# Query stacks kept as whole rows in scratch and read back in one transfer

**Profiler page.** The page is one execution under the profiler, slowest core; times in us unless marked ns, Lnnn a source line. Parts: engine busy times, 40 slices in busy tenths (PEclk is TensorE's granted clock), DMA queues, the critical chain, the costliest instruction groups (busy, mean ns, idle before and its releaser), DMA issues. The chain is left out here.

```text
span 768.6 us, 14809 instructions; the slowest of 8 cores (758.6 to 768.6 us)
## 1 busy us (share of the span) xinstructions
PE 672.9 (88%) x5440; PEld 585.1 (76%) x5440; DVE 489.6 (64%) x1267; ACT 418.1 (54%) x856; POOL 95.6 (12%) x141
## 2 busy tenths in 40 slices
PE   0468889888999799999999996879899899899996
PEld 0466778777777688988888896868678887787886
DVE  2537586678777566777787664384665546768653
ACT  1226667453656565555556562354676466557763
POOL 3211200124110100000000001031002112211020
PEclk9999899999999879999999999669999999999999
DMA  7597756778852034333333003875500666858100
GB/s 187 162 259 226 230 167 146 196 185 240 243 192 80 19 133 165 91 115 113 96 118 120 33 1 117 242 232 180 205 2 1 175 139 190 277 180 259 58 1 25
DMA packets 90103, 111.48 MB, mean 145 GB/s; under 512 B 65528, under 2 KB 82288, under 8 KB 84464
## 3 DMA queue, kind: packets, MB, share of 16 engines
q1 hardware_dynamic: 89072, 108.77, 48.0%
q10 hardware_dynamic: 960, 1.77, 0.9%
HBM read 80.34 MB, written 30.95 MB: 145 GB/s over the span
## 5 line engine op out<-in xcount | busy, mean ns | idle before, releaser
L1450 PE MATMUL psum<-kS,qS 128*112 128x376 f32 (+1 forms) x384 | 113.2, 368 | 17.3 <-DMA kS<-k_scratch 3.8
L1476 PE MATMUL psum<-qS,kS 128*125 128x224 f32 (+1 forms) x448 | 92.2, 310 | 10.3 <-ACT qS L1095 3.1
L1476 PEld LDWEIGHTS psum<-qS,kS 128*125 128x125 f32 (+1 forms) x448 | 72.9, 198 | 24.3 <-ACT L0P L1082 5.8
L1450 PEld LDWEIGHTS psum<-kS,qS 128*112 128x112 f32 x384 | 60.4, 187 | 38.4 <-DVE L2mx L1220 12.0
L1220 DVE TENSOR_REDUCE L2mx<-psum 112x1 f32<-112x375 f32 x128 | 66.1, 544 | 35.2 <-PE psum L1450 33.3
L1082 ACT ACTIVATE L2P<-psum 125x448 f32<-125x448 f32 (+1 forms) x112 | 57.0, 544 | 27.9 <-PE psum L1476 22.5
L1082 ACT ACTIVATE L0P<-psum 125x448 f32<-125x448 f32 (+1 forms) x112 | 58.3, 544 | 25.4 <-PE psum L1482 15.9
L1644 ACT ACTIVATE MOEhH<-MOEhf 128x448 fp32r<-128x448 f32 x72 | 41.1, 573 | 52.8 <-PE psum L199 51.0
L1770 DVE TENSOR_TENSOR MOEhL<-MOEhf,MOEhH 128x448 fp32r<-128x448 f32 x72 | 44.3, 620 | 31.5 <-ACT MOEhH L1644 30.5
L1216 DVE CUSTOM_DVE_ANT_0 L0junk<-psum,L0mb 112x112 f32<-112x112 f32 (+1 forms) x128 | 47.1, 407 | 15.4 <-PE psum L1450 14.7
L1635 ACT ACTIVATE MOEhf<-psum 128x448 f32<-128x448 f32 x72 | 38.2, 542 | 20.3 <-PE psum L199 15.7
(11 more groups left out here) (309 smaller groups left out, 1871.0 us busy)
## 6 DMA issues: line engine op xcount, KB each, us to landing
kS<-k_scratch SPq DMA_DIRECT2D x16, 1504.0 KB, 8.1
qS<-q_scratch SPq DMA_DIRECT2D x48, 224.0 KB, 5.4
w1f<-ffn_w_dram SPq DMA_DIRECT2D x9, 1024.0 KB, 9.2
w2f<-ffn_w_dram SPq DMA_DIRECT2D x9, 1024.0 KB, 6.3
k_scratch<-w2Hodd SPq DMA_DIRECT2D x24, 376.0 KB, 3.7
k_scratch<-w2Lodd SPq DMA_DIRECT2D x24, 376.0 KB, 4.4
attn_w<-attn_w_dram SPq DMA_DIRECT2D x5, 1024.0 KB, 7.0
ctx<-ctxT_dram SPq DMA_DIRECT2D x12, 375.0 KB
```

The lines of the kernel that those rows point to most:

```text
L1450: ins = pe.matmul(PS[0:S, 2 + k % 2, n * y.KP:(n + 1) * y.KP], qS[:, un.par, h // 2, h % 2, :], kS[:, un.par, h // 2, 0:y.KP], start=n == ...
L1476: ins = pe.matmul(PS[0:y.KS, k % 2, 2 * S * n:2 * S * (n + 1)], kS[:, un.par, j, kt * y.KS:(kt + 1) * y.KS], qS[:, un.par, j, :, :], start ...
```

**Timings so far.**

| what | before |
|---|---|
| median of 3 executions | 775.37 us (774.33 to 777.71) |
| profiled execution: its own time | 770.58 us |
| profiled execution: span of the slowest core | 768.6 us |
| TensorE matmul busy | 672.9 us (88%) |
| VectorE busy | 489.6 us (64%) |
| ScalarE busy | 418.1 us (54%) |
| main DMA queue, share of 16 engines | 48.0% |
| DMA packets, of them under 512 bytes | 90103, 65528 |
| bytes moved | 111.48 MB |

**Reference program.**

```
q = (norm(x) @ Wq + bq).reshape(B, 112, 16, 16)
k = (src @ Wk + bk).reshape(B, T, 16, 16)
v = (src @ Wv + bv).reshape(B, T, 16, 16)
scores = einsum('bqhd,bkhd->bhqk', q, k) / 4
out = einsum('bhqk,bkhd->bqhd', softmax(scores), v)
x = x + out.reshape(B, 112, 256) @ Wo + bo
```

**Modification.** The scratch of the queries holds, for each partition of the stack, all 8 x 2 x 112 values of its row, zeros included. The parts are written into the half that belongs to the partition's head. One transfer then reads the stack back, where two transfers of 64 partitions wrote only their own halves of `qS`. At the start the whole scratch is filled with zeros from the zeroed `qS`, where a small tile of zeros filled only the 16 rows that come ahead of the parts; GpSimd's memset of `qS` is moved up for it.

```diff
+def own_half(scratch):
+
+    size = 64 * H * S
+    halves = scratch.rearrange("(b x) -> b x", b=2)[:, 0:size]
+    return halves.rearrange("b (a r j n s) -> b a r j n s", a=4, r=16, n=2, s=S)[:, :, :, :, 0]
+
+def whole_rows(scratch):
+
+    return scratch[0:128 * H * S].rearrange("(p j n s) -> p j n s", p=128, n=2, s=S)
...
-            sp.wait_ge(*sg.at("zeros_set", 0))
+            sp.wait_ge(*sg.at("stack_zero", 0))
             for par in range(2):
-                for b in range(2):
-                    sp.dma_start(t["q_scratch"][par, b, 0:16].rearrange("r j s -> (r j) s"), zeros[:, :])\
-                        .then_inc(sg["q_zeroed"], 16)
+                sp.dma_start(whole_rows(t["q_scratch"][par]), m["qS"][:, par, :, :, :].bitcast(F32)).then_inc(sg["q_zeroed"], 16)
             sp.wait_ge(*sg.at("q_zeroed", 0))
...
+            pool.memset(m["qS"][:, :, :, :, :].bitcast(F32), 0.0).then_inc(sg["stack_zero"], 1)
             for part in (m["cH"], m["cL"]):
                 pool.memset(part[:, :, SC:SCP].bitcast(F32), 0.0).then_inc(sg["pads"], 1)
             pool.memset(m["power"][:, :], -0.5).then_inc(sg["power_set"], 1)
-            pool.memset(zeros[:, :], 0.0).then_inc(sg["zeros_set"], 1)
             pool.iota(m["iota"][:, :], pattern=[[1, E]], base=0, channel_multiplier=0,
                       allow_small_or_imprecise_dtypes=True)
-            pool.memset(m["qS"][:, :, :, :, :].bitcast(F32), 0.0).then_inc(sg["stack_zero"], 1)
...
                     rows = t["k_scratch"][un.par].rearrange("(b a r) j s -> b a r j s", b=2, a=4)\
-                        if st == "KD" else t["q_scratch"][un.par].rearrange("b (a r) j s -> b a r j s", a=4)
+                        if st == "KD" else own_half(t["q_scratch"][un.par])
...
-                    for b in range(2):
-                        sp.dma_start(qS[64 * b:64 * b + 64, un.par, :, b, :].bitcast(F32), t["q_scratch"][un.par, b])\
-                          .then_inc(sg[f"q_stacked{un.par}"], 16)
+                    sp.dma_start(qS[:, un.par, :, :, :].bitcast(F32), whole_rows(t["q_scratch"][un.par]))\
+                      .then_inc(sg[f"q_stacked{un.par}"], 16)
...
-    t["q_scratch"] = nc.dram_tensor("q_scratch", (2, 2, 64, H // 2, S), F32, kind="Internal").ap()
+    t["q_scratch"] = nc.dram_tensor("q_scratch", (2, 2 * (64 * H * S + S)), F32, kind="Internal").ap()
```

More of the change, by code:

```diff
@@ L359, in prepare @@
         tern = sb("tern", [128, 4, C, D])
-        zeros = sb("zeros", [128, S])
         sg.phase(power_set=1, quart_set=1, w_in0=16, w_in1=16, w_in2=16, w_in3=16, const_in=16 * 4, late_in=16 * 2, x_in=16,
                  x_stats=B, x_moments=B, root_step=2, ones_set=2, absum_set=4, gsum_psum=2, gamma_set=2, scale_set=1,
-                 geps_set=4, below=4, ternary=4, q_gain=1, c_hi=1, c_lo=1, zeros_set=1,
-                 q_zeroed=16 * 4, k_masked=16 * 4, ctx_in0=16, ctx_in1=16, stack_zero=1, pads=2, nm_zero=1,
+                 geps_set=4, below=4, ternary=4, q_gain=1, c_hi=1, c_lo=1,
+                 q_zeroed=16 * 2, k_masked=16 * 4, ctx_in0=16, ctx_in1=16, stack_zero=1, pads=2, nm_zero=1,
                  masks_cast=3)
@@ L697, in raised_by @@
              av_psum=4, av_sb=2, t1_psum=1, rden=1, o_norm=1, ot_psum=1, ot_sb=1, ot_lo=1, o_psum=1)
-    for name, copies in (("k_kept", 3), ("k_stacked", 1), ("q_kept", 3), ("q_stacked", 2)):
+    for name, copies in (("k_kept", 3), ("k_stacked", 1), ("q_kept", 3), ("q_stacked", 1)):
         n[f"{name}{un.par}"] = 16 * copies
```

**Forecast.** The prediction took TensorE, busy for 88% of the span, to bound the kernel. From 775.4 us it took off 4 us for the read-backs and added 2 us for the start: about 773.5 us, range 766 to 780.

**Effect.** The kernel now needs 0.99% more time.

The changed kernel takes 783.8 us (median of 8 executions), the kernel before 775.3 us (median of 8). The ratio is 1.0099 with a 95% interval of 1.0066 to 1.0132: slower by 7.7 us (5.1 to 10.2), worked out as 775.3 times the ratio less one. Disturbed executions are in the medians and left out of the ratio. The profiled executions lie further apart: the mean span of the 8 cores is 763.3 us before and 774.7 us after. Averaged over all executions that count for the ratios (of the kernel before the 22 that ran beside the experiments, of the changed kernel 6) the mean span is 763.5 us before and 772.5 us after, which is 9.0 us more. By this measure the profiled execution of the changed kernel is the longest of its six.

What follows compares the result with a forecast made beforehand.

Steps and rivals of the forecast that it cites:

- 4 us won with the read-backs: Query-stack read-backs: about half of TensorE's 7.2 us of waits for query stacks, and a little on key stacks, 4 us won.
- 2 us lost at the start: First block: zeroing grows from 0.22 to 1.8 MB, lands past the barrier by 1 to 4 us; 2 us lost.
- less work for the DMA engines and an earlier issue: Query read-backs: fewer small pieces on saturated DMA engines and earlier issue of what follows in the queue, behind 4 us won.
- the read-back's own growth from 6.0 to 6.6 us: Lone query read-back: 896 KB in long pieces about 6.6 us, two transfers today 6.0, so latency hardly changes.
- the waits of before, 7.2 us in all: TensorE and its weight loads idle until query stacks landed: 7.2 us, the most that could be won directly.
- the 5 to 8 forecast: Zeroing at the start: the extra 1.6 MB at 200 to 300 GB/s takes 5 to 8 us, landing at 27 to 30.
- The slack that swallows part of this: First block: 4.4 us between zeroing's end at about 21.9 us and barrier at 26.3 swallow most of the longer zeroing.
- The strongest way to the other side: Slow writes hold the barrier to 30 us, doubled reads delay key stacks: 780 us; slower by over 0.5% had chance 0.24.

**Why the prediction was wrong.**

The prediction was 773.5 us in a range of 766 to 780, 4 us won with the read-backs and 2 us lost at the start. Measured are 783.8 us, 7.7 us slower than before by the ratio and 9.0 us by the mean span of the 8 cores.

**The main cause.** The one transfer per unit reads 896 KB where two read 448 KB, and in a few units the read-back stands in a chain that TensorE has to wait for: the parts are written to the scratch, read back, and only then can the scores start. A unit is one layer for one sequence, and units are counted from 0. In unit 8, the first of the layer L1C, the chain grew by 2.1 us as the mean of 8 cores (4.1 to 4.7 us from the write's issue to the read's, 5.3 to 6.8 for the read-back), and TensorE's wait at its end from 0.5 to 2.6; in unit 6, the third of the layer L1S, the wait grew from 0.9 to 1.9. With the doubled read alone, in the old layout and without the larger zeroing (its upper half rows hold the next row in place of zeros, so its scores are not those of the reference), the mean span of the 8 cores grew by 7.4 us, TensorE's idle time for query stacks rose from 2.9 to 6.6 us per core, as in the changed kernel (6.8), and 5.5 us were lost between 140 and 190 us, where the changed kernel lost 5.2. With the read put back to 448 KB in the changed kernel, and the zeroing and the strided writes left, it took 775.95 us, a ratio of 1.0029, the mean span was 1.7 us above before in place of 9.0, and the idle time was 3.3 us. The rest is the zeroing at the start: alone it lengthened the mean span by 2.1 us.

**The step that failed.** The prediction said that less work for the DMA engines and an earlier issue would help, and counted 4 us won; the read-back's own growth from 6.0 to 6.6 us it put at nothing. In place of 4 us won, the doubled read alone cost 7.4 us of mean span. In this term the pieces were weighed and the bytes were not. As the mean of 8 cores the main queue kept each of the 16 DMA engines busy for 363.3 us before, and for 341.2 us when the pieces of the read-back were made 8 times longer at the same bytes (a kernel that puts the heads in the wrong places): 22.1 us for 21,888 / 16 = 1368 packets less on each engine, or 16 ns per packet. With the bytes doubled as well it was 373.7 us: 32.5 us for 11.0 MB / 16, or 21.2 GB/s per engine. A read-back thus saves 56 packets on each engine, 0.9 us, and adds 28.7 KB, 1.4 us. The doubled read gives the DMA engines more to do, not less. The times are those of one execution each, so the two unit prices are estimates. The read-back was issued in 0.36 us where its two transfers took 1.18 (unit 8, slowest cores), but nothing was won by that further down the queue: TensorE's idle time for key stacks grew from 1.7 to 3.0 us.

**What of it was right.** The prediction put a read-back at 6.6 us against 6.0 and said that this hardly changes. The mean over all units is 6.6 against 6.3 (the medians on the slowest cores are 7.1 for the one transfer and 5.4 for each of the two). But a mean over units was the wrong question. At the units 6, 7 and 8 the mean over the cores went from 6.2, 5.4 and 5.3 to 7.1, 6.2 and 6.8 us, and their writes to the scratch, beside the other traffic, from 3.9, 4.4 and 4.1 to 4.5, 5.2 and 4.7. In units 2, 9, 11, 13, 14, 15, 22 and 23 the read-back even became shorter, by up to 0.7 us, which won next to nothing, as TensorE had waited there for 1.0 us in all. The sum took the waits of before, 7.2 us in all, as the most that could change, which is a bound on a gain and none on a loss.

**The tail of a wait.** The idle time of TensorE and the lost time are not the same. Between 140 and 190 us the same matmuls took 50.3 us before and 55.5 after, as the mean of 8 cores. Gaps before matmuls grew by 2.4 us (6.7 to 9.1), and the time at the lower level of the granted clock (1.2 GHz in place of 2.4) from 3.4 to 10.8 us. So about half of the 5.2 us are longer matmuls. In unit 8 on the slowest cores, after a wait of 2.57 us one and the same matmul took 0.41 us in place of 0.28. The doubled reads alone showed the same, 55.8 us with 10.0 at the lower level, and the zeroing alone did not: 50.4 us with 3.3. With the read put back to 448 KB it was 51.3 us with 4.8. The Trainium skill, TensorE: Matmul & The Clock Gate, Part 1, has 1.2 GHz as the state of an idle engine and 2.4 GHz as that which activity releases; the granted clock of 1.00 before the wait and 0.50 behind it agrees.

**The start.** Lost were 2 us by the prediction. With the zeroing alone the kernel took 777.7 us, 3.0 us more (0.2 to 5.8), and in the traces the first matmuls behind the barrier were 2.6 us later. The mechanism and about the size were right. The extra zeros took about 5 us, the low end of the 5 to 8 forecast: they landed at 25.6 us as the mean of 8 cores (22.3 to 27.2), after 20.7. The slack that swallows part of this was smaller than assumed. The prediction read 4.4 us between the landing of the small zeroing and the barrier on the slowest core; over the 8 cores it was 1.4 to 4.4, 3.0 in the mean, and the changed kernel keeps 0.7 to 0.8 of it. On core 1, with 2.3 us of slack, the barrier moved from 21.1 to 27.8 us, on core 5, the slowest of before, from 26.3 to 26.6, and on core 2 it opened 2.9 us earlier. The mean moved by 2.7 us.

**The layout.** The strided writes were not in the sum, and rightly: the kernel with the changed layout and zeroing and reads of 448 KB (1.0029) is not slower than the one with the zeroing alone (1.0039).

The strongest way to the other side that the prediction named, a held barrier and doubled reads that delay key stacks, at 780 us, had both causes and named the smaller of two victims: TensorE's idle time for key stacks grew by 1.3 us (1.7 to 3.0), that for the query stack itself by 3.9 (2.9 to 6.8).

On short pieces, the Trainium skill, DMA: Bandwidth & Descriptors, section Why small descriptors are slow (HBM only), puts a fixed overhead on each packet. The trace agrees in direction, with the estimated 16 ns per packet above. The Trainium skill, DMA: Bandwidth & Descriptors, section Rules for kernel authors, advises one transfer of 128 partitions over two to disjoint halves. At the same bytes that held here, with a ratio of 0.9945 (this run changed the length of the pieces too); it did not outweigh a doubling of the bytes.

**What to carry to other kernels.**

Price a transfer in both coins, pieces and bytes, from two runs or rows of the same kernel, before zeros are moved to make it contiguous: here 8 times fewer pieces won 0.9 us of every DMA engine per read-back and twice the bytes took 1.4. Then look at the transfers whose landing an engine waits for, not at the mean of all: here two of 24 had most of the added wait, and the longer waits cost about as much again in clock. Read slack at a barrier on all cores: here the slowest core had 4.4 us of it and the mean was 3.0.

**What the runs showed of the hardware.**

- A read-back of 128 pieces of 3584 bytes landed 1.4 us earlier in the mean than two transfers with 1024 pieces of 448 bytes and the same bytes (4.9 against 6.3 us), and TensorE's idle time for it fell from 2.9 to 1.2 us. The kernel was 4.6 us faster by the medians and 3.8 by the mean span of the cores. The idle time alone makes up less than half of that; where the rest comes from stays open.
- The granted clock fell after a wait of 2.57 us on one core (0.65 and then 0.50 in the two rows behind it) and not in the two rows after a wait of 0.49 us on a core of the kernel before. The slow matmuls began 0.6 us after the end of that wait (0.38 and then 0.41 us each in place of 0.28). In the kernel with doubled reads they began 1.3 us after the end of a wait of 2.82 us.
- On the same core and for the same barrier, two executions can differ by more than the effect of a change: the barrier of core 2 opened 2.9 us earlier in the changed kernel, that of core 3 7.4 us later, and the mean of 8 cores 2.7 us later. With the larger zeroing alone the mean was 2.6 us later, and 2.1 with the read put back to 448 KB.
